# A Flamingo block on one core: a new order for the first units of SyncE's queue, the mask flag between two steps of the norm, and a bf16 part of K made by VectorE

## The chip, the cores and the metric

The kernel runs on one core of a Trainium2 chip. The metric is the device time of one execution in microseconds (us), lower is better. The core has a matrix engine (TensorE, PE), a vector engine (VectorE, DVE), an activation engine (ScalarE, ACT), a general engine (GpSimd, POOL) and SyncE (SP), which here only issues DMAs. ACT issues a few DMAs too. The engines run their own instruction streams in order and wait for each other through semaphores.

## What is computed

One gated cross-attention layer and one gated feed-forward layer, over 8 batches of 256 queries against 1601 keys each, width 128, 16 heads of 8. Cut to what matters:

```python
# x (8, 256, 128), ctx_1024 (8, 1601, 128), mask (256, 1601), all fp32
q, k, v = heads(_layernorm(x) @ Wq + bq), heads(ctx_1024 @ Wk + bk), heads(ctx_1024 @ Wv + bv)
scores = einsum('bhqd,bhkd->bhqk', q, k) / sqrt(8) + mask
x = x + tanh(g_xattn) * (merge(softmax(scores) @ v) @ Wo + bo)
h = gelu(qat_lora_linear(_layernorm(x), W_fc, b_fc, A_fc, B_fc))
x = x + tanh(g_ffn) * qat_lora_linear(h, W_proj, b_proj, A_proj, B_proj)
```

## The kernel before

**Stages.** First comes a projection stage of 32 steps, four for each batch's keys. In a step PE turns a part of the context (L1170), projects K (L1179) and V (L1187), and ACT evicts the three results (`take_ctx`, `take_k`, `take_v`). After 12 steps PE reads from memory a flag that says whether the mask is plain (only one row, shared by all queries) and branches. From step 15 on, chunks of the first score sweep are mixed in. Then comes the attention loop: 8 batches times 4 head groups, 32 units of work of 13 key tiles each. The feed-forward layer ends the program.

**Two sweeps.** Scores are computed twice. The first sweep (PE L1271, 16 chunks per unit, DVE L1016) finds the row maxima, over a unit ahead of the second. The maxima are turned by PE (`turn_max`, L1296), copied by ACT into `mx_t`, split by POOL into three bf16 parts (`split_max`, `mx_bf`), stored to memory and loaded into rows of the query operand `q_ops` (`load_max` on SP: L518 and L521; for unit 0 ACT does it, L832 and L836). The second sweep (PE L1319) adds them in the same matmul, so that ACT's exponential (L878) needs no bias; PE L1337 multiplies by V. PE waits for the maxima of the next unit at tile 11 of a unit, since the second sweep runs two tiles ahead.

**bf16 parts.** K and Q are split into three bf16 parts, whose products recover fp32 accuracy. Q goes in four parts of two batches: ACT evicts, DVE splits (`split_q`), SP stores (`store_q`, six DMAs). Batch 0's K is split by DVE in four chunks (`k0_split`), later batches by POOL (`split_k`) from an fp32 copy that SP stores (`leave`) and loads again (`load_k`); SP stores the parts (`store_k`) and `load_unit(b, g)` brings one head group's operands into `k_op` and `q_ops`: ten DMAs. `first_rows(g)` copies the mask's and the ones' rows of group g once, from `ext_sb`.

**Order on SP.** It is written out by hand. A wait on SP holds back all that stands behind it. In the projection stage it stores each batch's V and fp32 K (`leave`) when ACT has evicted it. Behind these come the loop over the 32 units (L533 on), which per unit loads operands for the next batch and then the next unit's maxima.

**The flag.** DVE compares the mask with its first row (`rng`, L984 to L992), PE turns the result (L1241), DVE reduces it (L998, `flag_t`), PE spreads it (L1244), and DVE scales `ext_sb` by it (L1005, `ext_flag`). PE waits for `ext_flag` before the branch. Between these DVE normalises x: `center_x(1)` (L929 to L931), `square_x(1)` (L935, L936), then POOL's `rstd_x(1)` and DVE's `scale_x(1)` (L941). The gates and `b_pj` are loaded by SP behind `first_rows(0)`; ACT waits for them at step 15 (L820).

## Time and profile before

| | us |
|---|---|
| median of 3 runs | 675.74 |
| lowest, highest | 675.4, 676.75 |
| the profiled execution | 673.45 |
| its span, first to last instruction | 671.7 |
| PE busy | 626.2 (93%) |
| VectorE busy | 549.3 (82%) |
| ScalarE busy | 547.8 (82%) |
| GpSimd busy | 276.7 (41%) |
| mean granted clock of PE | 0.976 of full speed |

The profile has a page with totals and, from the same trace, a table of busy time by stretches, timelines of single engines and the chain of waits that ended last. Times in them count from the start of the span. A timeline's row gives the start, the duration, the engine, the line, the operation with output and inputs, and the count; in brackets stands the idle time ahead of it with what ended it. Buffer numbers are left out of names, so `k_scr` may be `k32_scr`, and `work` is the tile that holds the context.

### The profile page before, as it was taken

To read this page: it belongs to the slowest core of one execution; us is meant where nothing else is said; L and a number is where in the kernel's file an instruction comes from. 1 tells how busy PE (TensorE), PEld (TensorE's weight loads), DVE (VectorE), ACT (ScalarE), POOL (GpSimd) and SP (SyncE) were. 2 spreads that over 40 slices of the span, in tenths; PEclk is the share of its full clock that TensorE was granted. 3 is DMA by queue.
4 is the path that set the end of the run, shared out by engine and by line. 5 is a ranking of instruction groups with operands and counts; after the bars stand their busy time and mean duration, and the time that the engine had idled before them with its cause. 6 is when DMAs were issued, how large, how long until landed. Compare 5 with 4: busy or idle time off the path is not lost.

```text
span 671.7 us, 17025 instructions
## 1 busy us (share of the span) xinstructions
PE 626.2 (93%) x6822; PEld 270.4 (40%) x6822; DVE 549.3 (82%) x652; ACT 547.8 (82%) x1092; POOL 276.7 (41%) x490
## 2 busy tenths in 40 slices
PE   6969988799999999999999999999999999999998
PEld 4755542233333333333333333333333333333487
DVE  6966767399999999999999999999999999984041
ACT  4736666499999999999999999999999999997453
POOL 3025334183438334842574266428442622270100
PEclk9979998599999999999999999999999999999899
DMA  8999968244262335335442534263424342000001
GB/s 303 312 312 311 330 240 243 54 85 102 52 173 51 99 61 165 64 86 117 107 100 50 141 83 100 54 171 66 108 53 131 58 105 53 3 2 2 1 25 41
DMA packets 47354, 77.52 MB, mean 115 GB/s; under 512 B 9871, under 2 KB 32439, under 8 KB 47274
## 3 DMA queue, kind: packets, MB, share of 16 engines
q1 hardware_dynamic: 45176, 71.35, 40.0%
q10 hardware_dynamic: 2098, 5.06, 2.4%
q8 instruction: 56, 0.92, 0.6%
q14 instruction: 24, 0.20, 0.1%
HBM read 49.54 MB, written 26.53 MB: 113 GB/s over the span
## 4 chain that ended last, share of the span: by engine, by line
PE 62%; DVE 19%; ACT 8%; issue 5%; SPq 3%; DMA 2%; POOL 0%; ACTq 0%; POOLq 0%; DVEq 0%
PE ps L1337 23%; DVE mx_part L1016 15%; PE ps L1319 12%; PE ps L1271 12%; ACT pt L878 7%; PE ps L1187 3%; PE ps L1179 3%; PE ps L1377 2%; PE ps L1390 2%; PE ps L1170 2%; DMA mx_scr<-mx_bf 1%; PE ps L1296 1%; PE ps L1359 1%; DVE mx_neg L1023 1%; SPq L432 1%
## 5 line engine op out<-in xcount | busy, mean ns | idle before, releaser
L1016 DVE TENSOR_REDUCE mx_part<-ps 128x2 f32<-128x800 f32 (+1 forms) x512 | 482.5, 988 | 61.4 <-PE ps L1271 51.5
L878 ACT ACTIVATE pt<-ps 128x512 f32<-128x512 f32 (+1 forms) x832 | 451.9, 596 | 62.7 <-PE ps L1319 49.5
L1337 PE MATMUL ps<-pt,v_op 128*32 128x256 f32 (+1 forms) x3328 | 270.1, 396 | 7.6 <-issue 7.6
L1319 PE MATMUL ps<-q_ops,k_op 54*128 54x256 bf16 (+1 forms) x1664 | 164.6, 277 | 13.2 <-DMA q_ops<-mx_scr 7.0
L1271 PE MATMUL ps<-k_op,q_ops 54*128 54x400 bf16 (+1 forms) x1024 | 175.0, 339 | 0.0
L1337 PEld LDWEIGHTS ps<-pt,v_op 128*32 128x32 f32 (+1 forms) x3328 | 66.7, 108 | 102.3 <-ACT pt L878 52.3
L1319 PEld LDWEIGHTS ps<-q_ops,k_op 54*128 54x128 bf16 (+1 forms) x1664 | 57.4, 96 | 110.5 <-ACT pt L878 81.9
L1271 PEld LDWEIGHTS ps<-k_op,q_ops 54*128 54x128 bf16 x1024 | 49.5, 93 | 122.0 <-issue 59.9
L633 POOL CAST mx_bf<-mx_t 8x128 bf16<-8x128 f32 x32 | 9.0, 283 | 187.9 <-ACT mx_t L844 176.7
L655 POOL TENSOR_TENSOR o_inv<-work,one_neg 128x8 f32<-128x8 f32 x32 | 52.8, 1649 | 20.4 <-ACT work L859 17.9
L602 POOL CAST k_pool<-k_pool 128x1601 bf16<-128x1601 f32 x7 | 10.7, 1523 | 57.0 <-DMA k_pool<-k_scr 47.0
L1179 PE MATMUL ps<-work,w_qkv 128*128 128x512 f32 (+1 forms) x64 | 30.6, 561 | 1.2 <-ACT mask_q L779 0.4
L1187 PE MATMUL ps<-w_qkv,work 128*128 128x128 f32 (+1 forms) x208 | 31.5, 293 | 0.1
L1187 PEld LDWEIGHTS ps<-w_qkv,work 128*128 128x128 f32 (+1 forms) x208 | 27.6, 198 | 10.1 <-issue 7.7
L1170 PE MATMUL ps<-ident,work 128*128 128x128 f32 (+1 forms) x104 | 19.5, 307 | 9.4 <-DMA work<-in_ctx 4.9
L759 ACT ACTIVATE work<-ps 128x512 f32<-128x512 f32 (+1 forms) x32 | 16.2, 506 | 12.9 <-PE ps L1170 9.6
L788 ACT ACTIVATE v_op<-ps 128x512 f32<-128x512 f32 (+1 forms) x32 | 16.6, 517 | 9.4 <-PE ps L1187 9.2
L908 ACT ACTIVATE pt<-ps,b_fc 128x256 f32<-128x256 f32 x32 | 13.1, 475 | 13.3 <-PE ps L1377 13.1
L608 POOL TENSOR_TENSOR k_pool<-k_pool 128x1601 bf16<-128x1601 f32 x7 | 22.7, 3246 | 0.1
L674 POOL TENSOR_TENSOR work<-work 128x64 f32<-128x64 f32 (+4 forms) x80 | 19.3, 241 | 6.3
L604 POOL TENSOR_TENSOR k_pool<-k_pool 128x1601 f32<-128x1601 f32 x7 | 21.1, 3016 | 0.1
L1170 PEld LDWEIGHTS ps<-ident,work 128*128 128x128 f32 (+1 forms) x104 | 13.4, 157 | 13.4 <-issue 10.4
(164 smaller groups left out, 442.6 us busy)
## 6 DMA issues: line engine op xcount, KB each, us to landing
k_scr<-k_pool SPq DMA_DIRECT2D x24, 400.2 KB, 5.4
k_op<-k_scr SPq DMA_DIRECT2D x64, 150.1 KB
k_op<-k_scr SPq DMA_DIRECT2D x64, 100.1 KB
v_scr<-v_op SPq DMA_DIRECT2D x8, 768.0 KB
q_ops<-q_scr SPq DMA_DIRECT2D x128, 48.0 KB
v_in<-v_scr SPq DMA_DIRECT2D x8, 768.0 KB
k_pool<-k_scr SPq DMA_DIRECT2D x7, 800.5 KB, 7.3
work<-in_ctx ACTq DMA_DIRECT2D x6, 768.0 KB
```

The costliest lines, as they stand in the source:

```text
L604: ins = nc.gpsimd.tensor_tensor(k32r, k32r, k_parts[:, 0, :], ALU.subtract)
L608: ins = nc.gpsimd.tensor_tensor(k_parts[:, 2, :], k32r, k_parts[:, 1, :], ALU.subtract)
L655: link(nc.gpsimd.tensor_tensor(o_inv[:, :, :], turned[:, :, :, HD], one_neg[:, :, :], ALU.pow))
L674: link(nc.gpsimd.tensor_tensor(part[:, :, 0:w], part[:, :, 0:w], part[:, :, w:2 * w], ALU.add))
L878: act.activation(pt[0:r, slot, hb * BANK:(hb + 1) * BANK], bank(step_bank(g, t, hb))[0:r, :], ACT.Exp).then_inc(exp_done, 1)
L1016: nc.vector.tensor_reduce(mx_part[:, g % 2, :, pr, qt, n], ps[:, 2 * (c % 2):2 * (c % 2) + 2, 0:hi - lo], AX.X, ALU.max).then_inc(s1_done, 1)
L1170: m = nc.tensor.transpose(bank(4)[:, (t % 4) * P:(t % 4) * P + r], ctx_in[0:r, p, t, :], ident[0:r, 0:r])
L1179: nc.tensor.matmul(bank(5)[:, 0:hi - lo], w_qkv[:, 1, :], ctxT[:, p, lo:hi], start=True, stop=True).then_inc(k_ps, 1)
L1187: m = nc.tensor.matmul(bank(6)[0:r, (t % 4) * D:(t % 4 + 1) * D], ctxT[:, p, t * P:t * P + r], w_qkv[:, 2, :], start=True, stop=True)
L1271: m = nc.tensor.matmul(outs[hb], q1_op[half(hb, 0, KR), slot, pr, qt * P:(qt + 1) * P], kv_k[half(hb, 0, KR), slot, pr, lo:hi], start=(arm ...
L1319: m = nc.tensor.matmul(outs[hb][:, pr, :], kv_k[half(hb, 0, KR), slot, pr, t * P:t * P + r], q2_op[half(hb, 0, KR), slot, pr, :], start=(a ...
L1337: m = nc.tensor.matmul(bank(PV_BANK)[32 * h:32 * h + 32, 0:S], v_op[0:r, g, t, h, :], pt[0:r, (KT * g + t) % 4, (h % 2) * BANK + (h // 2) ...
```

## The change

Four things change:

- On SP, after `leave(5)`, `store_k(1)` and `load_k(2)` now come first, then `leave(6)` and `leave(7)` without `store_q` between them. `first_rows(3)` and `load_unit(0, 3)` move into the loop's unit 0, behind `load_max(1)`. `store_q(2)` and `store_q(3)` move behind the maxima of units 1 and 2, and `load_ffn` from unit 1 to unit 3.
- For batch 0, ACT no longer evicts K twice (fp32 into `k_full`, bf16 into `k_parts`). DVE makes the bf16 part from the fp32 copy, one cast more per chunk.
- `center_x` is cut in two: `mean_x` (sum and mean) and `center_x` (subtraction). The flag's reduction now stands between them.
- `square_x(1)` moves from ahead of the flag's last step to behind `ext_flag`.

```diff
--- before.py
+++ after.py
@@ -501,14 +501,10 @@
             first_rows(2)
             load_unit(0, 2)
             leave(5)
-            leave(6)
-            store_q(2)
-            leave(7)
-            store_q(3)
             store_k(1)
             load_k(2)
-            first_rows(3)
-            load_unit(0, 3)
+            leave(6)
+            leave(7)
             def load_max(u):
 
                 par, slot = u % 2, u % G
@@ -543,7 +539,12 @@
                     load_unit(i, g)
                 if u + 1 < G * B:
                     load_max(u + 1)
-                if u == 1:
+                if u == 0:
+                    first_rows(3)
+                    load_unit(0, 3)
+                if u in (1, 2):
+                    store_q(u + 1)
+                if u == 3:
                     load_ffn()
                 if u % G == 0 and 0 < u // G < B - 1:
                     store_k(u // G + 1)
@@ -772,11 +773,7 @@
                     elif b in (3, 4, B - 1):
                         act.wait_ge(k32_stored[p], 16 * ((b - 1) // 2))
                 act.wait_ge(k_ps, n + 1)
-                if b == 0:
-                    act.activation(k_full[b][:, lo:hi], bank(5)[:, 0:hi - lo], ACT.Identity, bias=b_qk[:, 1:2])
-                    act.activation(k_parts[:, 0, lo:hi], bank(5)[:, 0:hi - lo], ACT.Identity, bias=b_qk[:, 1:2]).then_inc(k_ev, 1)
-                else:
-                    act.activation(k_full[b][:, lo:hi], bank(5)[:, 0:hi - lo], ACT.Identity, bias=b_qk[:, 1:2]).then_inc(k_ev, 1)
+                act.activation(k_full[b][:, lo:hi], bank(5)[:, 0:hi - lo], ACT.Identity, bias=b_qk[:, 1:2]).then_inc(k_ev, 1)
 
             def take_v(n):
                 b, p, c = step(n)
@@ -922,13 +919,16 @@
             for s_, d_ in ((pv_done, 4), (o_done, 4), (out_stored[0], 16), (out_stored[1], 16), (o_norm, 1), (out_ready, 1)):
                 dve.sem_inc(s_, d_)
 
+            def mean_x(part):
+                lo, hi = (0, CT) if part == 0 else (CT, B * QT)
+                dve.wait_ge(xr_loaded if part else x_loaded, 16)
+                link(nc.vector.reduce_sum(ln_sum[:, lo:hi], x_sb[:, lo:hi, :], AX.X))
+                link(nc.vector.tensor_scalar(ln_mean[:, lo:hi], ln_sum[:, lo:hi], 1.0 / D, None, ALU.mult))
+
             def center_x(part):
                 lo, hi = (0, CT) if part == 0 else (CT, B * QT)
-                dve.wait_ge(xr_loaded if part else x_loaded, 16)
-                xs = x_sb[:, lo:hi, :]
-                link(nc.vector.reduce_sum(ln_sum[:, lo:hi], xs, AX.X))
-                link(nc.vector.tensor_scalar(ln_mean[:, lo:hi], ln_sum[:, lo:hi], 1.0 / D, None, ALU.mult))
-                link(nc.vector.tensor_tensor(qn[:, lo:hi, :], xs, ln_mean[:, lo:hi].unsqueeze(2).to_broadcast([P, hi - lo, D]), ALU.subtract))
+                link(nc.vector.tensor_tensor(qn[:, lo:hi, :], x_sb[:, lo:hi, :], ln_mean[:, lo:hi].unsqueeze(2).to_broadcast([P, hi - lo, D]),
+                                             ALU.subtract))
 
             def square_x(part):
                 lo, hi = (0, CT) if part == 0 else (CT, B * QT)
@@ -960,6 +960,7 @@
                 link(nc.vector.memset(pairs[half(hb, 0, XR), :, :], ONES))
                 nc.vector.memset(pairs[half(hb, 0, PARTS), 0, :], 0.0).then_inc(q_ops_set, 1)
 
+            mean_x(0)
             center_x(0)
             square_x(0)
 
@@ -973,6 +974,7 @@
             for c in range(TT):
                 lo, hi = CH[c]
                 dve.wait_ge(k_ev, c + 1)
+                link(nc.vector.tensor_copy(k_parts[:, 0, lo:hi], k_full[0][:, lo:hi]))
                 link(nc.vector.tensor_tensor(k_full[0][:, lo:hi], k_full[0][:, lo:hi], k_parts[:, 0, lo:hi], ALU.subtract))
                 link(nc.vector.tensor_copy(k_parts[:, 1, lo:hi], k_full[0][:, lo:hi]))
                 nc.vector.tensor_tensor(k_parts[:, 2, lo:hi], k_full[0][:, lo:hi], k_parts[:, 1, lo:hi], ALU.subtract).then_inc(k0_split, 1)
@@ -993,16 +995,17 @@
 
             dve.wait_ge(bvo_ps, 1)
             nc.vector.tensor_tensor(bo_all[:, :], bank(7)[:, 0:D], bo_all[:, :], ALU.add).then_inc(bvo_ready, 1)
-            center_x(1)
+            mean_x(1)
             dve.wait_ge(flag_ps, 1)
             nc.vector.reduce_max(flag_t[:, :], bank(7)[0:1, 0:P], AX.X).then_inc(flag_row, 1)
             dve.wait_ge(flag_row, 1)
             nc.vector.tensor_copy(general_i[:, :], flag_t[:, :]).then_inc(flag_ready, 1)
-            square_x(1)
+            center_x(1)
             dve.wait_ge(flag_ps, 2)
             link(nc.vector.tensor_scalar(plain[:, :], bank(7)[:, 0:1], -1.0, 1.0, ALU.mult, ALU.add))
             dve.wait_ge(ext_in, 16)
             nc.vector.tensor_scalar(ext_sb[:, :], ext_sb[:, :], plain[0:XR, 0:1], None, ALU.mult).then_inc(ext_flag, 1)
+            square_x(1)
             link(nc.vector.tensor_scalar(mask_c[:, :, BODY:KEYS], mask_q[:, :, BODY:KEYS], -BIG, BIG, ALU.max, ALU.min))
             nc.vector.tensor_scalar(mask_c[:, :, 0:BODY].rearrange("p q (t k) -> p q t k", t=FULL), body(mask_q[:, :, 0:BODY]),
                                     -BIG, BIG, ALU.max, ALU.min).then_inc(mask_clamped, 1)
```

First place: SP from the store of batch 6's fp32 K to the first load_max. `L420` is the last DMA of a `leave`, `L432` is `store_q`, `L415` `store_k`, `L427` `load_k`, `L466` `first_rows`, `L472` the first DMA of `load_unit`. Before:

```order
L420 DMA k_scr<-mask_q 128x1601
L432 DMA q_scr<-q_first 16x8x512 x6
L405 DMA v_scr<-v_op 128x1536
L406 DMA v_scr<-v_op 65x128
L420 DMA k_scr<-mask_q 128x1601
L432 DMA q_scr<-q_first 16x8x512 x6
L415 DMA k_scr<-k_pool 16x8x1601 x3
L427 DMA k_pool<-k_scr 128x1601
L466 DMA k_op<-ext_sb 6x2x1601 x2
L472 DMA k_op<-k_scr 24x2x1601
```


(load_unit's other nine DMAs follow, and then load_max.) With the change, from behind `leave(5)`:

```order
L415 DMA k_scr<-k_pool 16x8x1601 x3
L427 DMA k_pool<-k_scr 128x1601
L405 DMA v_scr<-v_op 128x1536
L406 DMA v_scr<-v_op 65x128
L420 DMA k_scr<-mask_q 128x1601
L405 DMA v_scr<-v_op 128x1536
L406 DMA v_scr<-v_op 65x128
L420 DMA k_scr<-mask_q 128x1601
L514 DMA mx_scr<-mx_bf 8x384
L517 DMA q_ops<-mx_scr 3x4x128 x2
L466 DMA k_op<-ext_sb 6x2x1601 x2
L472 DMA k_op<-k_scr 24x2x1601
```


The two `store_q` are gone from between the `leave`s, `store_k(1)` and `load_k(2)` stand ahead of `leave(6)`, and the maxima (L514, L517) stand ahead of `first_rows(3)` and `load_unit(0, 3)`.

Second place: DVE from the sum of the second part of x to the second square of it; `flag_t` and `general_i` are the flag, `ext_sb` its last use. Before:

```order
L929 TENSOR_REDUCE ln_sum<-x_all 128x12
L930 TENSOR_SCALAR ln_mean<-ln_sum 128x12
L931 TENSOR_TENSOR v_op<-x_all,ln_mean 128x1536
L998 TENSOR_REDUCE flag_t<-ps 1x1
L1000 CAST general_i<-flag_t 1x1
L935 TENSOR_TENSOR k_op<-v_op 128x1536
L936 TENSOR_REDUCE ln_var<-k_op 128x12
L1003 TENSOR_SCALAR plain<-ps 128x1
L1005 TENSOR_SCALAR ext_sb<-ext_sb,plain 6x1601
```


With the change:

```order
L925 TENSOR_REDUCE ln_sum<-x_all 128x12
L926 TENSOR_SCALAR ln_mean<-ln_sum 128x12
L1000 TENSOR_REDUCE flag_t<-ps 1x1
L1002 CAST general_i<-flag_t 1x1
L930 TENSOR_TENSOR v_op<-x_all,ln_mean 128x1536
L1005 TENSOR_SCALAR plain<-ps 128x1
L1007 TENSOR_SCALAR ext_sb<-ext_sb,plain 6x1601
L935 TENSOR_TENSOR k_op<-v_op 128x1536
L936 TENSOR_REDUCE ln_var<-k_op 128x12
```


The flag's reduction moved ahead of the subtraction, and `plain` and `ext_sb` moved ahead of the square and its sum.

## Rows read from the trace of the kernel before

**Rows 1.** The page's first part: engine, busy us, share of span, instructions.

```profile
PE 626.2 (93%) x6822; PEld 270.4 (40%) x6822; DVE 549.3 (82%) x652; ACT 547.8 (82%) x1092; POOL 276.7 (41%) x490
```

**Rows 2.** Stretches: bounds, length, busy per engine, granted clock, DMA share, GB/s.

```profile
118.00:135.00 17.00, 12.98 (x107) 4.43 (x107) 7.15 (x9) 8.20 (x17) 2.16 (x5) 0.60 0.28 52
135.00:152.00 17.00, 16.37 (x213) 5.88 (x205) 15.99 (x19) 15.62 (x32) 14.98 (x33) 1.00 0.41 86
```

**Rows 3.** Timeline of PE, 103 to 150: start, us, instructions [idle before, releaser].

```profile
104.01 0.41 PE L1271 MATMUL ps<-k_op,q_ops 54*128 54x401 bf16 x2
...
104.56 0.27 PE L1296 MATMUL ps<-ident,mx_neg 128*8 128x128 f32 x1
...
114.53 0.34 PE L1271 MATMUL ps<-k_op,q_ops 54*128 54x400 bf16 x2
121.92 0.61 PE L1319 MATMUL ps<-q_ops,k_op 54*128 54x256 bf16 x4 [7.05 <-DMA q_ops<-mx_scr]
...
132.73 0.27 PE L1296 MATMUL ps<-ident,mx_neg 128*8 128x128 f32 x1
...
148.72 0.27 PE L1296 MATMUL ps<-ident,mx_neg 128*8 128x128 f32 x1 [0.23 <-DVE mx_neg L1023]
```

**Rows 4.** The chain that ended last, 84 to 125: start, us, what.

```profile
86.90 3.28 DMA mx_scr<-mx_bf
...
115.20 5.03 DMA mx_scr<-mx_bf
...
120.53 1.35 DMA q_ops<-mx_scr
```

**Rows 5.** Timeline of SP's DMA queue, 20 to 140: start, us of issue, what.

```profile
30.75 0.46 SPq L460 DMA_DIRECT2D ext_sb<-m_scr  x1
...
98.51 5.33 SPq L432 DMA_DIRECT2D q_scr<-q_first  x6
103.88 2.28 SPq L415 DMA_DIRECT2D k_scr<-k_pool  x3
...
107.44 1.61 SPq L466 DMA_DIRECT2D k_op<-ext_sb  x2
...
127.05 1.04 SPq L472 DMA_DIRECT2D k_op<-k_scr  x3
...
130.50 1.34 SPq L476 DMA_DIRECT2D q_ops<-q_scr  x1
135.66 0.28 SPq L518 DMA_DIRECT2D mx_scr<-mx_bf  x1
136.91 0.56 SPq L521 DMA_DIRECT2D q_ops<-mx_scr  x2
```

**Rows 6.** Timeline of POOL, 60 to 112.

```profile
70.66 3.24 POOL L608 TENSOR_TENSOR k_pool<-k_pool 128x1601 bf16<-128x1601 f32 x1
...
107.17 0.42 POOL L639 TENSOR_TENSOR mx_bf<-mx_t,mx_bf 8x128 bf16<-8x128 f32 x1
```

**Rows 7.** Timeline of DVE, 14 to 45.

```profile
16.45 0.43 DVE L977 CAST k_pool<-pt 128x512 bf16<-128x512 f32 x1
...
22.41 0.69 DVE L948 TENSOR_TENSOR v_op<-v_op,q_first 128x512 f32<-128x512 f32 x1 [0.58 <-ACT q_first L802]
...
34.81 1.74 DVE L935 TENSOR_TENSOR k_op<-v_op 128x1536 f32<-128x1536 f32 x1
36.58 1.75 DVE L936 TENSOR_REDUCE ln_var<-k_op 128x12 f32<-128x1536 f32 x1
...
38.43 0.63 DVE L1005 TENSOR_SCALAR ext_sb<-ext_sb,plain 6x1601 bf16<-6x1601 bf16 x1
```

**Rows 8.** Timeline of PE, 30 to 60.

```profile
40.17 1.11 PE L1170 MATMUL ps<-ident,work 128*128 128x128 f32 x4 [4.06 <-issue]
...
54.53 0.66 PE L1170 MATMUL ps<-ident,work 128*128 128x128 f32 x4
```

**Rows 9.** Timeline of ACT, 40 to 60.

```profile
51.70 0.20 ACT L820 ACTIVATE tgates<-gates 128x2 f32<-128x2 f32 x1 [0.58 <-DMA b_pj<-in_L_ffn_b_proj]
```

## The prediction, made before the changed kernel ran

> **What bounds the kernel now.** I read the page's busy time first: TensorE (PE) is busy in 93% of the span [rows 1], so a microsecond counts only where PE stands still or runs at half clock. The table by stretches shows where: in 118 to 135 us PE had a granted clock of 0.60 and DMA was nearly idle, while the next 17 us are full at clock 1.00 [rows 2]. PE's timeline gives the place. PE finishes a chunk at 114.53 + 0.34 = 114.87 and starts again only at 121.92, after 7.05 us of idle time that a DMA ended: q_ops<-mx_scr, the negated row maxima of head group 1, which the second sweep over group 1 needs at its first tile [rows 3]. The maxima are turned once in each head group's unit of work (L1296), so this instruction is a clock for the loop: 104.56, 132.73, 148.72. The second distance is 15.99 us, the first 28.17, so this one stall costs 28.17 - 15.99 = 12.18 us: 7.05 idle, and 5.13 because PE then worked at half clock (1.2 instead of 2.4 GHz) until it was back at full clock in the same stretch.
>
> Why was the DMA late? GpSimd (POOL) had the split maxima ready at 107.17 + 0.42 = 107.59 [rows 6]. The store of them was issued on SyncE (SP) at 115.20, landed 5.03 us later, and the load after it took 1.35 more [rows 4]. SP was not waiting for anything in between, it was issuing: from 98.51 on without a pause, store_q(3) in 5.33 us, store_k(1) in 2.28, load_k(2), first_rows(3) and load_unit(0,3) [rows 5]. So the lateness is SP's queue, 7.6 us of issue plus about 3.8 us of landing time beyond the 1.25 us that the same store takes in the next unit (135.66 to 136.91) [rows 5].
>
> **The move on SP.** The change takes store_q(2), store_q(3), store_k(1), load_k(2), first_rows(3) and load_unit(0,3) away from between the last `leave` and the first load_max. The store of group 1's maxima can then go at 107.6, when POOL is done, since SP is idle from 98.5 on. It lands after 1.25 us in an empty ring, or 5.03 us if it lands as slowly as before; the second issue and landing add 0.3 + 1.35. That is 110.5, at worst 114.3, and PE asks at 114.87. Even the bad end is in time, so the whole 12.18 us goes. What is next late? Three candidates:
> - Group 3's operands. They are now issued behind the wait for the maxima. PE wants them at the first chunk of group 3. The first chunk of group 2 stands at 104.01, 0.55 ahead of a turn [rows 3], so that of group 3 comes at 104.01 + 15.99 = 120.0. SP is free for them at about 109.4; two first_rows 1.6 us, then one load_unit, which in a quiet ring went from 127.05 to 130.50 + 1.34 = 131.84, 4.8 us [rows 5]. Issued by 115.8; with 1.5 to 3 us to land that is 117.3 to 118.8. Slack 1 to 3 us: cost 0, but the thinnest cover in this change.
> - Group 2's maxima, behind load_unit(1,0). They are due 10.3 us after the turn at 104.56 + 15.99 = 120.55, so at 130.9. POOL is ready 3.0 us after the turn, 123.6. SP's load_unit(1,0), which waits for the copy of group 0's sums, was begun 5.1 us after PE's restart at half clock [rows 3, 5]; counted from 114.87 it ends by 124.8. Then 1.25 + 0.3 + 1.35: landed by 127.7. Cost 0.
> - store_q(2) and store_q(3) in the loop stand behind load_max in units 1 and 2: 5.3 us of issue at most [rows 5], before SP's next wait on a unit of 16 us. They carry batches 4 to 7 and nobody wants them soon. load_ffn, two units later, feeds only the last batch. Cost 0 each.
>
> store_k(1) and load_k(2) move the other way, ahead of leave(6): POOL has batch 1's parts at 70.66 + 3.24 = 73.9 [rows 6], and SP arrives there later, after load_unit(0,2) and leave(5), so there is no new wait. They put two megabytes ahead of leave(6), some 6 us of ring time (an estimate: the five megabytes issued from 96.9 to 115.2 had landed by 120). In that stretch lies the first mx_scr store, issued by ScalarE (ACT) at 86.90, 3.28 us to land [rows 4], with ACT blocked behind it and PE fed by ACT. What it costs there: zero if it shares the engines as before, up to 5.03 - 3.28 = 1.75 if it lands as slowly as the one at 115.20; a gain is excluded as the rings only get fuller. It is nearest to the first case (ACT's own queue, rings busy then too): I take 0.3. The Trainium skill (DMA: Bandwidth & Descriptors, section Queues, rings and completion order) has each DMA engine take turns between the queues packet by packet; by that the depth of SP's backlog would not matter, the term would be 0 and the sum 0.3 better. The 3.28 beside the quiet 1.25 shows that taking turns is not free.
>
> **The flag and the fp32 copy of K.** On VectorE (DVE) batch 0's K gets a first cast per chunk: 0.43 us with 0.04 behind it for 512 columns [rows 7], three times, and a narrow one of about 0.24: +1.65 us. DVE waited 0.58 us for ACT's q at 22.41 [rows 7], which ACT, relieved of four evictions of 0.6 to 0.7 us, now has early. So the flag part comes 1.07 later. Then square_x(1) leaves the path to ext_flag: from 34.81 to 38.25 = 3.44 us [rows 7]. ext_flag (end of the 38.43 row, 39.06) comes 3.44 - 1.07 = 2.37 earlier, if the ext_sb load, issued after 30.75 [rows 5] by the same 1.1 to 1.7 us, has landed: 3.28 to 5.03 after 32.1 is 35.4 to 37.1, and DVE wants it at 36.1. PE then restarts at about 37.8 or up to 1.0 later instead of 40.17 [rows 8]; its own evictions were no limit there. The clock, which fell in this gap as well, may or may not fall in the shorter one.
>
> But this gain is mostly not kept. SP's store_k(0) waits for k0_split (+1.65) and store_q(0) for q_split (+1.07), and everything SP issues down to the gate and bias loads comes as much later. ACT at 51.70 had waited 0.58 us for exactly that, b_pj [rows 9]. The copy that PE's turn at 54.53 needs [rows 8] comes 0.7 us after it, so PE can be at most 54.53 - 52.4 = 2.1 us earlier than before, less what b_pj is later: 2.1 - 1.65 = 0.5 to 2.1 - 1.07 = 1.0. If the rings catch up the lateness, 1.9 to 2.1; if the earlier context load of ACT also takes bandwidth from them, another 1 to 1.5 us are lost and the front is 1.0 slower. I take +0.5, the strict end, ends -1.0 and +1.9. scale_x(1) and the rstd on POOL slide by about 1 us net and are wanted well after 50. Cost 0.
>
> **Sum.** 12.18 + 0.5 - 0.3 = 12.4 us. The profiled execution took 673.45 us (span 671.7): 661.05. The median of the runs shown is 2.29 above it, 675.74, which gives 663.3.
>
> **Rivals.**
> - Group 3's loads come late (the first candidate). For it: they share the ring with nothing by my count, yet the same number of DMAs took long when the rings were full, 0.89 us each in the 98.51 row [rows 5]. Twelve at that pace and 5 us to land: 109.4 + 10.7 + 5 = 125.1, 5.1 late. The old stall cost 12.18 for 7.05, 1.73 per microsecond, so 8.8 of the gain: 672.1. Against it: nothing else is queued after 103 or so. 0.10.
> - The same mechanism further out ends slower. The break-even is 12.4 / 1.73 = 7.2 us late, landing at 127.2. At 128.7 it costs 15.1 and the kernel takes 678.4. That needs a ring much slower than in any row. 0.04.
> - The change does not do what it says: the wait at 114.87 stays as some other release (o_done, the mask, the v load) takes its place and PE again loses most of the 12 us; 674 to 676. The trace names no second waiter there and PE ran straight through this place in the unit after. 0.03.
> - Front gain kept whole because the clock does not fall and b_pj is early: 12.18 + 1.9 = 14.1, 661.6. Front lost and mx_scr slow: 12.18 - 1.0 - 1.75 = 9.4, 666.3. Both lie in the forecast's own range.
>
> **How the numbers follow.** Forecast 663.3 with its ends 661.6 and 666.3: 0.83. Beyond them half to one microsecond for the spread of the runs below, and above, part of the first rival: 660.5 to 668.0 leaves out less than 2 in 10. About 0.2% (1.4 us) is what a measurement here can tell from no change. Faster: forecast and first rival, 0.93. Same 0.03. Slower 0.04.
>
> **What would show it.** Right: L1296 turns some 16 us apart from the first on; no idle over 1 us on PE after 105 us; clock 1.00 in the stretch after unit 0; the mx_scr store issued on SP within 0.1 us of POOL's last split step and landed in 1 to 3 us. PE's gap at 36 to 40 shorter, ACT's wait for b_pj longer than 0.58. Wrong: a wait of PE for k_op or q_ops near 120; a longer wait of ACT behind its mx_scr store near 87; the median above 668.

## The result and the profile after the change

| | before | after |
|---|---|---|
| median of 6 runs each, same chip | 675.57 us | 671.85 us |
| lowest, highest | 674.83, 677.69 | 670.71, 673.18 |
| ratio, 95% interval | | 0.9939 [0.9920, 0.9957] |
| the profiled execution | 673.45 us | 671.81 us |
| its span | 671.7 us | 670.0 us |

The change saves 0.6%, 3.7 us. 663.3 was forecast, with 668.0 as the upper end, so the sign was right and the size was wrong: nearly nine of the forecast's twelve microseconds are missing. PE's timeline of the changed kernel, read at the same marks as [rows 3] (L1274 is the former L1271, L1299 the former L1296), tells where:

```profile
38.21 1.04 PE L1173 MATMUL ps<-ident,work 128*128 128x128 f32 x4 [2.93 <-issue]
...
54.77 0.52 PE L1274 MATMUL ps<-k_op,q_ops 54*128 54x401 bf16 x2 [5.74 <-DMA k_op<-ext_sb]
...
90.38 0.27 PE L1299 MATMUL ps<-ident,mx_neg 128*8 128x128 f32 x1
...
100.00 0.37 PE L1173 MATMUL ps<-ident,work 65*128 65x65 f32 x1 [1.91 <-ACT work L760]
...
114.84 0.27 PE L1299 MATMUL ps<-ident,mx_neg 128*8 128x128 f32 x1
...
131.12 0.35 PE L1274 MATMUL ps<-k_op,q_ops 54*128 54x401 bf16 x2
...
131.94 0.27 PE L1299 MATMUL ps<-ident,mx_neg 128*8 128x128 f32 x1 [0.23 <-DVE mx_neg L1026]
...
147.79 0.27 PE L1299 MATMUL ps<-ident,mx_neg 128*8 128x128 f32 x1 [0.23 <-DVE mx_neg L1026]
```

Two more marks of the kernel before, from the same view of its trace, complete the comparison. The chunk is the very first one of the first score sweep, and it stands there with no wait:

```profile
50.72 0.35 PE L1271 MATMUL ps<-k_op,q_ops 54*128 54x401 bf16 x2
...
84.52 0.27 PE L1296 MATMUL ps<-ident,mx_neg 128*8 128x128 f32 x1
```

| mark on PE | before | after | later by | of it new in this stretch |
|---|---|---|---|---|
| restart after the branch | 40.17 | 38.21 | -1.96 | -1.96 |
| first chunk of the first sweep | 50.72 | 54.77 | 4.05 | 6.01 |
| maxima of unit 0 turned | 84.52 | 90.38 | 5.86 | 1.81 |
| maxima of unit 1 turned | 104.56 | 114.84 | 10.28 | 4.42 |
| maxima of unit 2 turned | 132.73 | 131.94 | -0.79 | -11.07 |
| maxima of unit 3 turned | 148.72 | 147.79 | -0.93 | -0.14 |

So the stall that the forecast aimed at is gone: the distance between the turns of units 1 and 2 fell from 28.17 to 17.10 us, by 11.07 where 12.18 was forecast. But PE reaches that place 10.28 us later than before. The table by stretches shows both losses as lost clock and lost busy time (columns as in [rows 2]):

```profile
50.00:67.00 17.00, 12.23 (x59) 6.71 (x59) 6.12 (x7) 6.55 (x13) 5.75 (x3) 0.80 0.78 266
101.00:118.00 17.00, 15.11 (x110) 5.90 (x109) 8.98 (x10) 10.06 (x23) 1.59 (x5) 0.74 0.29 114
118.00:135.00 17.00, 16.39 (x203) 6.28 (x204) 15.32 (x17) 15.36 (x32) 9.31 (x13) 1.00 0.52 102
```

The kernel before had PE busy for 16.84 us at clock 1.00 in 50 to 67, and for 13.61 at 0.90 in 101 to 118. In 118 to 135, where it had 12.98 at 0.60 [rows 2], the changed one is full at 1.00.

**The first loss** is a wait for `k_op<-ext_sb`: the mask's and the ones' rows that `first_rows(0)` copies. The chain of waits (start, length, what) shows that copy in flight for 11.55 us; further down the same chain, the store of the first maxima:

```profile
43.08 11.55 DMA k_op<-ext_sb
...
92.75 5.92 DMA mx_scr<-mx_bf
```

ACT's timeline shows that it isn't this copy alone that is slow. ACT waits for the fp32 K's store of batch 1, and then for `b_pj`, which landed 10.2 us after its issue where it had taken 7.1:

```profile
43.12 0.69 ACT L776 ACTIVATE pt<-ps,b_qk 128x512 f32<-128x512 f32 x1 [3.23 <-DMA k_scr<-pt]
...
46.04 0.34 ACTq L750 DMA_DIRECT2D work<-in_ctx  x1
...
55.38 0.20 ACT L817 ACTIVATE tgates<-gates 128x2 f32<-128x2 f32 x1 [5.98 <-DMA b_pj<-in_L_ffn_b_proj]
...
92.75 0.30 ACTq L829 DMA_DIRECT2D mx_scr<-mx_bf  x1
98.70 0.60 ACTq L833 DMA_DIRECT2D q_ops<-mx_scr  x2
99.34 0.60 ACT L760 ACTIVATE work<-ps 128x512 f32<-128x512 f32 x1 [3.92 <-DMA mx_scr<-mx_bf]
```

**The second loss** is in the last three of these rows. ACT issues the store of unit 0's maxima at 92.75 and can go on only at 98.7, because the store takes 5.92 us to land and not 3.28 [rows 4]. PE, which ACT feeds, stands still for 1.91 us at 98.1 and then works at half clock (0.50 in the 6.5 us from 100.0). What the rings carried just before that store differs most of all. Before, 84 to 87 and 87 to 90.2 (the store was issued at 86.90):

```profile
84.00:87.00 3.00, 2.92 (x22) 1.86 (x21) 3.00 (x5) 1.71 (x5) 1.49 (x4) 1.00 0.27 109
87.00:90.20 3.20, 3.20 (x20) 1.85 (x18) 2.71 (x4) 1.86 (x3) 2.42 (x1) 1.00 1.00 392
```

After, 90 to 92.7 and 92.7 to 98.7 (issued at 92.75), from the same view:

```profile
90.00:92.70 2.70, 2.62 (x20) 1.74 (x19) 2.70 (x5) 1.70 (x5) 1.46 (x4) 1.00 1.00 346
92.70:98.70 6.00, 5.39 (x32) 3.02 (x30) 4.43 (x6) 1.78 (x3) 3.82 (x5) 1.00 0.98 296
```

Before, the DMA engines had drained (share 0.27) when the store was issued: SP issued nothing from 79.28 to 86.31, as it waited in `leave(6)` for what ACT had still to evict. Now `store_k(1)` and `load_k(2)` fill the pause ahead of `leave(6)`, as SP's timeline shows; below them, the part of the move that went as planned:

```profile
23.48 2.48 SPq L415 DMA_DIRECT2D k_scr<-k_pool  x3
...
42.16 1.71 SPq L466 DMA_DIRECT2D k_op<-ext_sb  x2
...
86.65 4.39 SPq L415 DMA_DIRECT2D k_scr<-k_pool  x3
91.15 1.00 SPq L427 DMA_DIRECT2D k_pool<-k_scr  x1
92.20 1.41 SPq L405 DMA_DIRECT2D v_scr<-v_op  x1
...
117.72 0.28 SPq L514 DMA_DIRECT2D mx_scr<-mx_bf  x1
118.99 0.58 SPq L517 DMA_DIRECT2D q_ops<-mx_scr  x2
```

POOL finished the maxima of unit 1 at 117.28 + 0.42 = 117.70; SP issued their store at 117.72, and it had landed by 118.99.

### The profile page after: what moved, and what is told of

It reads as the page before. It is cut to its first block, busy times and chain, and to the rows that moved or that the text cites. A ratio compares the mean times of both kernels' runs of the same rounds, so it can differ in the third digit from the quotient of the medians.

```text
span 670.0 us, 17026 instructions
## 1 busy us (share of the span) xinstructions
PE 624.6 (93%) x6822; PEld 270.3 (40%) x6822; DVE 550.3 (82%) x656; ACT 545.8 (81%) x1088; POOL 277.3 (41%) x490
## 4 chain that ended last, share of the span: by engine, by line
PE 61%; DVE 20%; ACT 8%; issue 4%; DMA 4%; SPq 1%; ACTq 0%; POOL 0%; POOLq 0%; DVEq 0%
PE ps L1340 23%; DVE mx_part L1019 16%; PE ps L1322 13%; PE ps L1274 12%; ACT pt L875 7%; PE ps L1182 2%; PE ps L1190 2%; PE ps L1380 2%; PE ps L1393 2%; DMA k_op<-ext_sb 2%; PE ps L1299 1%; DMA bv_col<-in_L_xattn_bv 1%; PE ps L1173 1%; DMA mx_scr<-mx_bf 1%; DVE mx_neg L1026 1%
## 5 line engine op out<-in xcount | busy, mean ns | idle before, releaser
L1274 PE MATMUL ps<-k_op,q_ops 54*128 54x400 bf16 (+1 forms) x1024 | 175.0, 338 | 5.7 <-DMA k_op<-ext_sb 5.7
L1274 PEld LDWEIGHTS ps<-k_op,q_ops 54*128 54x128 bf16 x1024 | 49.5, 93 | 127.8 <-issue 66.3
```

The lines of the kernel that those rows point to most:

```text
L1274: m = nc.tensor.matmul(outs[hb], q1_op[half(hb, 0, KR), slot, pr, qt * P:(qt + 1) * P], kv_k[half(hb, 0, KR), slot, pr, lo:hi], start=(arm ...
```

## The experiments

In all, 12 kernels ran, in three groups; the kernels of one group share a chip and its runs of the kernel before. The ratios are to those.

| kernel | median us | before, same chip | ratio [95%] |
|---|---|---|---|
| SP's order alone | 668.68 | 673.69 | 0.9936 [0.9908, 0.9964] |
| flag alone | 675.36 | 673.69 | 1.0026 [0.9996, 1.0055] |
| cast alone | 672.30 | 673.69 | 1.0001 [0.9968, 1.0034] |
| flag and cast | 675.93 | 673.69 | 1.0017 [0.9990, 1.0045] |
| the changed kernel again | 669.69 | 673.63 | 0.9936 [0.9914, 0.9958] |
| changed, leave(6) first | 667.57 | 673.63 | 0.9916 [0.9886, 0.9945] |
| changed, first_rows(0) earlier | 666.93 | 673.63 | 0.9900 [0.9871, 0.9930] |
| changed, context load later | 667.09 | 673.63 | 0.9917 [0.9887, 0.9946] |
| SP's order, leave(6) and leave(7) first | 664.24 | 675.31 | 0.9828 [0.9789, 0.9868] |
| changed, leave(6) and leave(7) first | 666.49 | 675.31 | 0.9869 [0.9842, 0.9896] |
| the same, context load later | 663.57 | 675.31 | 0.9824 [0.9797, 0.9850] |
| the same, and first_rows(0) earlier | 660.96 | 675.31 | 0.9794 [0.9756, 0.9832] |

### The parts alone

**SP's order alone.** The SP part of the change on the kernel before; DVE and ACT as before.

```diff
             leave(5)
-            leave(6)
-            store_q(2)
-            leave(7)
-            store_q(3)
             store_k(1)
             load_k(2)
-            first_rows(3)
-            load_unit(0, 3)
+            leave(6)
+            leave(7)
...
+                if u == 0:
+                    first_rows(3)
+                    load_unit(0, 3)
+                if u in (1, 2):
+                    store_q(u + 1)
-                if u == 1:
+                if u == 3:
                     load_ffn()
```

> The kernel before with the new order on SP alone. Theory A: the front of the program (0 to 60 us) stays as before, PE turns the first maxima near 84.5 and those of unit 2 some 17 us after those of unit 1 instead of 28.2 (gain 11 to 12 us), and the first mx_scr store lands late again (5 to 6 us instead of 3.3, since store_k(1) and load_k(2) now stand in the rings), which costs up to 4 us: 7 to 9 us faster than before, about 667.5. Rival B: the late mx_scr of the changed kernel comes from the front's lateness and not from the order on SP; then this kernel gains the full 12 us, about 663.5.

Measured: 668.68, ratio 0.9936, the same as the whole change. PE's and ACT's timelines of its profiled execution (ACT's rows last):

```profile
84.95 0.27 PE L1297 MATMUL ps<-ident,mx_neg 128*8 128x128 f32 x1
94.50 0.28 PE L1171 MATMUL ps<-ident,work 65*128 65x65 f32 x1 [1.84 <-ACT work L760]
107.97 0.27 PE L1297 MATMUL ps<-ident,mx_neg 128*8 128x128 f32 x1
125.11 0.27 PE L1297 MATMUL ps<-ident,mx_neg 128*8 128x128 f32 x1 [0.23 <-DVE mx_neg L1024]
```

```profile
87.33 0.30 ACTq L833 DMA_DIRECT2D mx_scr<-mx_bf  x1
93.20 0.60 ACTq L837 DMA_DIRECT2D q_ops<-mx_scr  x2
93.84 0.60 ACT L760 ACTIVATE work<-ps 128x512 f32<-128x512 f32 x1 [3.85 <-DMA mx_scr<-mx_bf]
```

With the front as it was, PE turns the first maxima at 84.95, as before (84.52). So the loss up to 90 us comes with the other two parts. The slow store of the maxima (87.33 + 5.85) and the stretch to the next turn, 23.02 us instead of 20.04, are there without them: this loss is the SP order's own, and so is the gain of 11.03 us behind it (28.17 to 17.14).

**The flag's move alone**: `center_x` cut in two and `square_x(1)` behind `ext_flag`.

```diff
-            center_x(1)
+            mean_x(1)
             dve.wait_ge(flag_ps, 1)
...
-            square_x(1)
+            center_x(1)
...
             nc.vector.tensor_scalar(ext_sb[:, :], ext_sb[:, :], plain[0:XR, 0:1], None, ALU.mult).then_inc(ext_flag, 1)
+            square_x(1)
```

> The kernel before with the flag moved up alone (mean_x, flag, center_x, ext_flag, square_x); K's first part is still made by ACT. Theory A: PE starts again after the branch some 3 us earlier, then waits at its first chunk for the DMA k_op<-ext_sb, because batch 5's context load is issued earlier and takes ring time ahead of those rows: no gain or a loss, between -1 and +3 us (slower). Rival C: the lateness of those rows comes only from SP's queue starting later (the cast on DVE); then this kernel gains up to 2 us from the earlier restart.

Measured: 675.36, ratio 1.0026; no gain. DVE's timeline shows why:

```profile
39.27 0.63 DVE L1009 TENSOR_SCALAR ext_sb<-ext_sb,plain 6x1601 bf16<-6x1601 bf16 x1 [2.17 <-DMA ext_sb<-m_scr]
```

DVE comes early and waits for the load of `ext_sb`. PE restarted only at 42.15, after 5.37 us, and the first chunk waited 1.46 for its rows: the restart that was expected 3 us earlier came 2 us later. Not all of that is the edit's: in this execution SP issued `store_k(0)` at 24.43, 2.6 us later than before (21.86), ahead of the moved code, and the load of `ext_sb` at 33.96 instead of 30.75. That the load had its cover from the 3.4 us of `square_x(1)` is argued from the wait of 2.17, and fits six other traces, told further down.

**The cast alone**: ACT's second eviction of batch 0's K goes, DVE casts.

```diff
-                if b == 0:
-                    act.activation(k_full[b][:, lo:hi], bank(5)[:, 0:hi - lo], ACT.Identity, bias=b_qk[:, 1:2])
-                    act.activation(k_parts[:, 0, lo:hi], bank(5)[:, 0:hi - lo], ACT.Identity, bias=b_qk[:, 1:2]).then_inc(k_ev, 1)
-                else:
-                    act.activation(k_full[b][:, lo:hi], bank(5)[:, 0:hi - lo], ACT.Identity, bias=b_qk[:, 1:2]).then_inc(k_ev, 1)
+                act.activation(k_full[b][:, lo:hi], bank(5)[:, 0:hi - lo], ACT.Identity, bias=b_qk[:, 1:2]).then_inc(k_ev, 1)
...
                 dve.wait_ge(k_ev, c + 1)
+                link(nc.vector.tensor_copy(k_parts[:, 0, lo:hi], k_full[0][:, lo:hi]))
```

> The kernel before with only K's first bf16 part made by DVE. DVE's chain to the flag is 1.0 us longer and SP's store_k(0) 1.6 us later. Theory A: PE restarts about 1 us later and the rows of ext_sb land 1 to 2 us later than before; 1 to 3 us slower in the end. Rival C (the cast explains most of the front's loss): 4 to 6 us slower, PE waits over 3 us for k_op<-ext_sb.

Measured: 672.30, ratio 1.0001, no difference, where 1 to 3 us slower was expected. The first chunk came at 51.77 with a wait of 1.19, ACT waited 2.09 for `b_pj`.

**Both together** (the two diffs above in one kernel; only their marks stand here), SP's order as before.

```diff
-            center_x(1)
+            mean_x(1)
...
-            square_x(1)
+            center_x(1)
...
+            square_x(1)
...
+                link(nc.vector.tensor_copy(k_parts[:, 0, lo:hi], k_full[0][:, lo:hi]))
```

> Flag and cast together, SP's order as before. Theory A: front as in the changed kernel: PE waits 5 to 6 us for k_op<-ext_sb near 49 to 55, the first maxima are turned near 90, and the stall of 7 us at the maxima of unit 1 stays; about 5 to 6 us slower than before, 681. Rival D: the stall in unit 1 hides the front's loss (SP's queue is the chain there and does not care when PE comes), then it is the same as before within 2 us.

Measured: 675.93, ratio 1.0017; the 5 to 6 us slower that were expected didn't come. In its profiled execution (680.74, the longest of the eleven) the front is that of the changed kernel:

```profile
54.55 0.52 PE L1273 MATMUL ps<-k_op,q_ops 54*128 54x401 bf16 x2 [5.24 <-DMA k_op<-ext_sb]
...
91.15 0.27 PE L1298 MATMUL ps<-ident,mx_neg 128*8 128x128 f32 x1
...
128.44 0.61 PE L1321 MATMUL ps<-q_ops,k_op 54*128 54x256 bf16 x4 [5.77 <-DMA q_ops<-mx_scr]
```

So the first loss belongs to these two parts and has its full size when they are together. The other traces bear that out: the first maxima are turned at 84.40 to 84.95 in the three kernels with neither part and at 87.3 to 91.2 in eight of the nine with both (the last kernel below has 85.31). With the cast alone it was 85.55; with the flag alone 87.31, of which 2.6 us are that execution's late start. The median moved by 1 to 2 us only. Part of that is seen in the last row: the old stall is still there and shrinks, 5.77 instead of 7.05, when PE comes later. How much of the rest is the one long profile isn't settled by these runs.

### What makes the two transfers late

**The changed kernel again**, as the base of this group.

> The changed kernel once more, as the partner of the next three on the same chip. PE waits 4 to 6 us for k_op<-ext_sb near 50, ACT 3 to 4 us behind its mx_scr store near 92: 0.6% faster than before, about 671.

Measured: 669.69, ratio 0.9936. The same picture in its trace: first chunk at 52.73 after a wait of 6.10, the maxima's store issued at 90.90 and landed at about 97.0, ACT's wait 4.11, turns at 88.53, 113.17 and 130.27.

**leave(6) first.** The pause of SP comes back ahead of the bulk.

```diff
             leave(5)
+            leave(6)
             store_k(1)
             load_k(2)
-            leave(6)
             leave(7)
```

> The changed kernel with leave(6) ahead of store_k(1) and load_k(2) on SP, so that these two megabytes are issued behind ACT's mx_scr store and not in front of it. Theory A (SP's backlog in the rings makes mx_scr slow): it lands in 3.3 us as before, ACT's wait of 3.9 falls to about 1, PE does not fall to half clock there: 3 to 4 us faster than the changed kernel, 667 to 668. Rival E (what counts is only that the rings are busy at all, as each DMA engine takes turns between the two queues): no change within 1 us.

Measured: 667.57, 2.1 us below the changed kernel, intervals overlapping. ACT's timeline:

```profile
90.20 0.30 ACTq L829 DMA_DIRECT2D mx_scr<-mx_bf  x1
93.45 2.23 ACTq L833 DMA_DIRECT2D q_ops<-mx_scr  x2
95.73 0.60 ACT L760 ACTIVATE work<-ps 128x512 f32<-128x512 f32 x1 [2.87 <-issue]
```

The store lands in 3.25 us again. But now `store_k(1)` stands right behind `leave(6)` and is being issued from 91.20 for 4.44 us, and ACT's own issue of two small DMAs takes 2.23 us, where it took 0.60 in the changed kernel. ACT still lost 2.87 us, PE 0.85, and the distance of the turns was 23.53. The transfer was only half of the cure. (The wait for the rows was only 1.77 us in this trace, with the front's code of the changed kernel; PE had restarted at 40.26 and came to its first chunk at 52.45.)

**first_rows(0) and the gates earlier**, ahead of `leave(2)`, the 1.6 MB of batch 2's V and fp32 K.

```diff
             load_unit(0, 0)
-            leave(2)
             sp.wait_ge(ext_flag, 1)
             first_rows(0)
...
+            leave(2)
             load_k(1)
```

> The changed kernel with first_rows(0) and the gate and bias loads ahead of leave(2) on SP. Theory A (the rows of ext_sb are late because 1.6 MB of stores stand ahead of them in the rings): they land 4 us earlier, PE's wait of 5.7 us falls to 1 to 2 us: 3 to 5 us faster than the changed kernel, about 667. Rival F: batch 4's K then waits for leave(2)'s store, ACT's wait only moves and the gain is under 1.5 us.

Measured: 666.93, 2.8 us below the changed kernel, intervals overlapping. In the profiled execution, at 671.16 the second longest of its eleven, the loads of the gates and `b_pj` landed within 3.2 to 3.3 us and PE's wait for the rows is gone. Another has come instead, smaller: ACT waited 5.00 us at 56.17 for `k_scr<-pt`, the store that now stands behind, and PE 2.94.

**The context load later.** ACT loads the context of batch 5 after step 17 instead of 15, behind these small transfers.

```diff
-                if c == TT - 1 and b + 2 < B:
+                if c == TT - 1 and b + 2 < B and b != 3:
                     load_ctx(b + 2)
+                if n == 4 * TT + 1:
+                    load_ctx(5)
```

> The changed kernel with ACT's load of batch 5's context issued after step 17 instead of in step 14. Theory A (the earlier context load takes ring time from SP's queue): the rows of ext_sb land about 2 us earlier, PE's wait falls from 5.7 to 3.5 to 4 us, 1.5 to 3 us faster than the changed kernel. Rival C (the lateness is SP's own, from the later k0_split): no change.

Measured: 667.09, 2.6 us below the changed kernel, intervals overlapping. The second of the two copies landed after 7.88 us instead of 9.69, and `b_pj` after 6.8 instead of 9.1. So the transfers got faster by some 2 us with the context load out of the way. PE's wait for the rows fell from 6.10 to 3.95, but that isn't the same thing: SP issued the copies 1.8 us later and PE restarted at 39.63 instead of 36.79, and the first chunk came at 52.69, no sooner than the 52.73 of the changed kernel. Of the 4.1 us between the two profiled spans, 2.2 us lie in the last stretch of the program, behind the last turn, where this execution stayed at clock 1.00 and the other didn't.

### The bulk behind both leaves

**SP's order, with both leaves first**; front as before the change.

```diff
             leave(5)
+            leave(6)
+            leave(7)
             store_k(1)
             load_k(2)
-            leave(6)
-            leave(7)
```

(against SP's order alone)

> The kernel before with the new order on SP, but store_k(1) and load_k(2) behind leave(7), ahead of the first load_max: nothing is added to the rings around ACT's mx_scr store. Theory A: that store lands in about 3.3 us and blocks ACT for 2 us as in the kernel before, turn to turn from unit 0 to 1 is 20 to 21 us as there (23.0 with the new order alone), and unit 1 follows 16 to 17 us later: 10 to 12 us faster than before, about 663. Rival G: load_max(1) now queues behind two megabytes and the old stall returns in part: PE waits over 2 us for q_ops<-mx_scr, gain 5 to 8.

Measured: 664.24, ratio 0.9828, 11.1 us below the kernel before. PE's and ACT's timelines (ACT's rows last):

```profile
84.40 0.27 PE L1297 MATMUL ps<-ident,mx_neg 128*8 128x128 f32 x1
102.45 0.27 PE L1297 MATMUL ps<-ident,mx_neg 128*8 128x128 f32 x1
120.25 0.34 PE L1272 MATMUL ps<-k_op,q_ops 54*128 54x401 bf16 x2 [1.51 <-DMA q_ops<-q_scr]
120.74 0.27 PE L1297 MATMUL ps<-ident,mx_neg 128*8 128x128 f32 x1
```

```profile
86.78 0.30 ACTq L833 DMA_DIRECT2D mx_scr<-mx_bf  x1
90.02 0.71 ACTq L837 DMA_DIRECT2D q_ops<-mx_scr  x2
90.77 0.60 ACT L760 ACTIVATE work<-ps 128x512 f32<-128x512 f32 x1 [1.34 <-DMA mx_scr<-mx_bf]
```

The store's landing is back at 3.24 us and nothing else is being issued when ACT issues the load. The stretch between the first two turns is 18.05 us, against 23.02 with SP's order alone and 20.04 before the change: 5 us come back here, most of the gap between the forecast's 12 and the 5 that SP's order alone gave. That it is also 2 us below the 20.04 of before fits ACT's issue of the two small loads, 0.71 us here and 1.45 there, where SP was issuing the six DMAs of `store_q(2)` beside it; no run isolates this. A new wait appears where the prediction had its thinnest cover, 1.51 us for group 3's `q_ops<-q_scr` at 120.25, and it is cheap.

**The changed kernel with both leaves first**, the same edit on the changed kernel.

> The changed kernel with store_k(1) and load_k(2) behind leave(7). Theory A: 3 to 4 us faster than the changed kernel, and slower than the same order with the front of the kernel before by what the front costs: 1 to 4 us. If the front of the changed kernel costs nothing on average, the two are equal within 1 us.

Measured: 666.49, 2.25 us above the kernel just shown; the intervals of the two overlap. Its trace has the same front loss (first chunk at 52.95 after 5.91 of wait, turn of the first maxima at 88.42 against 84.40), and the same cure behind it (18.05 to the next turn).

**The same, with the context load later.**

> As the last one, and ACT's load of batch 5's context issued after step 17. Theory A: both losses of the changed kernel are smaller; 2 to 3 us faster than without the later load, about 662: the best of these.

Measured: 663.57, 2.9 us less than without it; the slowest of its five executions is faster than the fastest of the kernel just shown. Only 1.0 us of that is there at the first chunk (51.93 after a wait of 1.71, against 52.95) and 1.1 at the first turn (87.28).

**And first_rows(0) earlier.**

> As the last one, and first_rows(0) with the gate and bias loads ahead of leave(2). The rows land early; ACT waits for leave(2)'s store instead. If that wait is only moved, the same as the last one within 1 us; if PE gets through its first chunk without a wait, 1 to 2 us faster.

Measured: 660.96, ratio 0.9794 [0.9756, 0.9832], 14.4 us below the kernel before and the lowest median of all; its interval overlaps with that of the kernel just shown. PE doesn't wait for the rows any more; ACT waits 2.31 us at 54.20 for `k_scr<-pt`. The first turn is 2 us earlier than there (85.31), but both come to the turn of unit 2 at 123.20. What this profiled execution leads by at its end is again clock behind the last turn: 1.00 in the 45 us from there, 0.92 in the kernel just shown. So the traces don't show that this move is worth anything.

## Why the prediction was wrong, step by step

**Right: the bound and the stall; its price was 1.0 us too high.** PE's wait for group 1's maxima came from what SP was still issuing. With that moved away it is gone; 11.07 of 12.18 us came back. The missing 1.1 us was never the stall's. The prediction took 15.99, the next distance, for a stretch without a stall. But the stretch from a batch's second turn to its third also holds PE's output projection (L1353 and L1359), and in the later batches of the kernel before it takes 16.96:

```profile
180.41 0.27 PE L1296 MATMUL ps<-ident,mx_neg 128*8 128x128 f32 x1 [0.23 <-DVE mx_neg L1023]
...
197.37 0.27 PE L1296 MATMUL ps<-ident,mx_neg 128*8 128x128 f32 x1 [0.23 <-DVE mx_neg L1023]
```

So the stall cost 28.17 - 16.96 = 11.21 us, 7.05 idle and 4.16 of half clock, and nearly all of it came back; the changed kernel's stretch of 17.10 has clock 1.00 throughout.

**Right: the three candidates.** In the changed kernel no operand of group 3 was late (the chunk at 131.12 has no wait), group 2's maxima were in time, and `store_q` in the loop cost nothing. The first candidate was the right place for the thin cover: it opened, by 1.1 to 2.0 us, in three of the four kernels with both leaves first, where PE came earlier.

**Right: DVE's arithmetic.** The casts took 0.41 us each; `store_k(0)` was issued at 23.48 instead of 21.86, 1.62 later where 1.65 was worked out. `ext_flag` came earlier (L1007 at 35.93 instead of 38.43) and PE restarted at 38.21, where 37.8 or up to 1.0 later was said. That rested on the condition that the load of `ext_sb` had landed, and the traces in which it had (restarts at 36.74 to 38.21) are only three of the nine that have both parts: in the other six DVE waited 1.8 to 2.4 us for it and PE restarted at 39.5 to 41.0, so the flag's gain was nearly all gone.

**Wrong: the front, +0.5 forecast, -5.9 measured** (4.05 at the first chunk, 1.81 more until the turn at 90.38; the granted clock was 0.64 in 50 to 57, 1.00 before the change). The step that failed is the cap: it took `b_pj` for the only transfer that could hold PE, and slid it by the lateness of its issue. The copies ahead of it stood in the sum at nothing. Two things were left out:
- The copies of `first_rows(0)`, issued just ahead of `b_pj`, feed PE's first chunk. They had landed just in time, so no row named them; a small shift made them the wait, 5.74 us of PE in the changed kernel. The kernel with SP's order alone, whose front has the old code, already has 0.93 us of it.
- They weren't issued much later (42.16 against 41.85), they took longer: the second landed 11.55 us after its issue, where in the kernel before it had taken 8.0 at most. ACT, freed by the earlier restart, issued the context load at 46.04 instead of 47.77, so it was in flight beside the copies for longer.

It isn't that the rings had moved less by then. From 21 to 50 us the changed kernel moved 448 KB less than the kernel before, but its repeat moved 102 KB more and the changed kernel with both leaves first 401 KB more, and they waited 6.10 and 5.91 us all the same, while the one with leave(6) first moved 472 KB less and waited 1.77. What does separate the traces is when ACT issued the context load. First the changed kernel with both leaves first, then the one with leave(6) first; the front's code is the same:

```profile
41.17 11.64 DMA k_op<-ext_sb
...
44.06 0.33 ACTq L750 DMA_DIRECT2D work<-in_ctx  x1
```

```profile
45.28 7.04 DMA k_op<-ext_sb
...
47.69 0.34 ACTq L750 DMA_DIRECT2D work<-in_ctx  x1
```

In four traces it was issued at 43.64 to 46.33, and the copy took 9.5 to 11.6 us. In six it was issued at 47.24 or later and in two it was moved away, and the copy took 6.8 to 8.1. (The two kernels with `first_rows(0)` earlier are left aside.) All four with the early load have both parts of the change, and in three of them PE had restarted early, at 36.74 to 38.21: there the flag's gain made the loss by the same step that counted it as a gain. The prediction named this load as a possible 1 to 1.5 us; in the medians, moving it is worth 2.6 (intervals overlapping) and 2.9 us. This is a grouping of traces with two runs that move the load; why executions of the same front fall on either side stays open.

**Wrong in size: the store of unit 0's maxima, -0.3 forecast with 1.75 as its worst, -4.4 measured** (24.46 us between the turns instead of 20.04). "ACT's own queue, rings busy then too" was the reason for taking the low end, and it wasn't read off a row: the rings were drained, at a share of 0.27, in the 3 us ahead of the store, and SP stood still. The 3.28 us was the price of a store that goes into an empty ring with a bulk transfer right behind it. In a full ring it takes 5.9. Two more things multiplied it: PE, fed by ACT, stood still for 1.9 us and then worked at half clock. Of the Trainium skill's rule of turns between the queues (DMA: Bandwidth & Descriptors, Queues, rings and completion order) the prediction said that by it the depth of SP's backlog wouldn't matter. These runs don't separate depth from a ring that is merely busy, but that reading gave a term of 0, and the measurement decides against it: on ACT's queue the store took 3.2 to 3.3 us in the nine traces in which the rings had been at a share of 0.09 to 0.34 in the 3 us ahead of it, and 5.85 to 6.1 in the five in which that share was 0.97 or more.

**The account.** 11.07 - 5.86 - 4.42 = 0.79 us is left at the turn of unit 2, and 1.7 us at the end of the profiled span; the medians differ by 3.7. Executions of one kernel differ by some 2 to 3 us here in either direction (the changed kernel's eleven: 666.89 to 671.70), in the front and behind the last turn of the maxima, so the profile places the losses and the medians size the sum. Of the two losses only the second is sized by medians too: both leaves first, on otherwise equal kernels that ran in different groups, took the ratio from 0.9936 [0.9908, 0.9964] to 0.9828 [0.9789, 0.9868] and from 0.9936 [0.9914, 0.9958] to 0.9869 [0.9842, 0.9896]. What flag and cast cost in the median is 0 to 2.3 us: equal ratios with the order of the change, 2.25 us with both leaves first (intervals overlapping). The traces put it higher up to the last turn of the maxima: 592.82 with SP's order alone against 599.32 in the changed kernel, 588.76 against 593.95 with both leaves first. Part of this lead is lost at the very end: in the two kernels with the old front and the new order, SP's last wait, for the store of the output, is 3.4 us, and in the kernel before and the changed one it is 1.4. No run says why, or whether every execution has it.

**The range** ended at 668.0 because each unknown's bad end was a landing time seen elsewhere in the trace. "Front lost and mx_scr slow" was in it, at 1.0 and 1.75 us.

## What to carry to other kernels

A transfer that lands just ahead of its use leaves no row with a wait, and so no row to bound it by; when a change shifts a front, compare issue, landing and first use of every small transfer in it, whether anything waits or not. Before bulk traffic moves into a queue's pause, look at what runs in that pause: a 6 KB store that an engine waits for got the drained ring as a present. And a wait on TensorE is priced with the half clock behind it: 7.05 us of idle cost 11.2 here. To price a stall, take as the stretch without it one that holds the same instructions, from a later round of the loop.

## What the runs showed of the hardware

- The same 6 KB store landed after 1.27 us on SP's queue in a quiet ring. On ACT's it took 3.2 to 3.3 us when the rings were nearly drained at its issue and filled right behind it (share 0.09 to 0.34 in the 3 us ahead, then 0.95 to 0.97; nine traces), and 5.85 to 6.1 us in rings full ahead of it and behind it (0.96 to 1.05; five traces).
- Loads of 0.5 KB on SP took 3.2 to 3.5 us to land when they stood ahead of `leave(2)`, 4.7 to 5.9 us behind it where the context load was issued late or moved away (the kernel before among them), and 6.4 to 9.6 us behind it in the four traces with the early context load.
- The time to issue DMAs isn't fixed: two small ones on ACT took 0.60 to 0.72 us, 1.45 to 1.51 us while SP was issuing the six of `store_q(2)`, and 2.23 us while it was issuing three large ones in 4.44 us.
- After PE had stood still for 1.91 us at 98 us, the granted clock was 0.50 (1.2 instead of 2.4 GHz) in the 6.5 us from 100.0; without that gap, in the kernel with SP's order and both leaves first, it was 1.00 throughout 84 to 118.
